# A fused perceiver layer: GpSimd's powers and half of a normalisation moved, rotated residues, probabilities turned together, one routing spread

### Which function is being tuned?

```
x = x + xattn(LN(x), ctx)   # 16 query heads, 4 KV heads, head size 128
    q, k = rope(rms(x wq)), rope(rms(x wk)); k_ctx = rms(ctx wk_ctx)
    keys = [128 context keys, 64 own keys], own ones causal
    softmax(q k / sqrt(128)) v, then wo
x = x + ssm(LN(x))          # selective scan over 64 steps, 16 states, 256 channels
x = x + ffn(LN(x))
    h = rms(.)*ln1; 16-head causal attention over 64 tokens, head size 128, residual
    h = rms(.)*ln2; softmax gate over 16 experts, top 6, renormalised
    sum over experts of cw * ed(silu(eg h) * (eu h)), inner size 176, plus shared expert of 352
```

### Which lines change?

- The inverse roots leave GpSimd: ScalarE computes exp(-0.5 ln(v + eps)) (`inverse_root`), in cross-attention as `logarithms` and `roots` between squares and copies, in the other stages ahead of their first copies.
- GpSimd normalises batch 0 in one instruction; ScalarE keeps batch 1.
- PR becomes one buffer of 2 x 384 columns: [context 0, own 0, own 1, context 1]. `p_turn(s, 0)` makes 2 transposes (context 0), `p_turn(s, 1)` 4: context 1, and the own keys of both batches together. `values(s, 0)` makes one product, `values(s, 1)` three. The own keys' turn is contiguous.
- Roundings and residues are rotated: ScalarE rounds up to two pieces before PT[0]; VectorE and GpSimd form residues of pieces rounded in an earlier step (but for GpSimd's piece 5 and the last), VectorE ahead of q's rope.
- VectorE: `keep_v` comes behind the maxima.
- Experts: routed inner rows are dealt so that row p of every routed unit is of expert p // 8. One spread serves all 22 routed units; its selection table shrinks from 1408 KB to 64 KB.

```diff
-XA_SPLITS = [([4], [5]), ([6, 7], [8]), ([9], [10]), ([11], [12]), ([13], [14]), ([15], [16]), ([17], [18]), ([], [])]
+XA_ROUNDS = [([5, 6], [7]), ([8, 9], []), ([10, 11], []), ([12, 13], []), ([14, 15], []), ([16, 17], []), ([18], []), ([], [])]
+XA_DVE_RESTS = [[4], [6], [8], [10], [12], [14], [16], []]
+XA_POOL_RESTS = [[5], [7], [9], [11], [13], [15], [17], [18]]
+def inverse_root(act, out, log, var, eps, scale, logged, count):
+    act.activation(log, var, ACT.Ln, bias=eps, scale=scale).then_inc(logged, 1)
+    act.wait_ge(logged, count)
+    return act.activation(out, log, ACT.Exp, scale=-0.5)
...
 ScalarE, project_context(s):
+                logarithms(s, slice(0, 4), 2 * s)
                 act.activation(VC[s % 3][:], kv[:, :, HD:], ACT.Copy).then_inc(J_act[bank], 1)
+                roots(s, slice(0, 4), 2 * s)
 project_kv(s):
                 square(s, 4, J[bank][:, 0:HD]).then_inc(J_act[bank], 1)
+                act.wait_ge(J_act[bank], n + 1)
+                logarithms(s, slice(4, 7), 2 * s + 1)
+                roots(s, slice(4, 7), 2 * s + 1)
 run(s):
                 exps(s, 0)
                 exps(s, 1)
-                normalise(s, 0)
                 normalise(s, 1)
-                for j in XA_SPLITS[s][0]:
+                if s == TILE0_LAST + 1:
+                    first.deviation(act)
+                for j in XA_ROUNDS[s][0]:
                     w.round(act, j)
...
-                act.activation(PT[0][:], T[bank][:, :].rearrange("p (a n) -> p a n", a=2), ACT.Copy).then_inc(T_read[bank], 1)
+                act.activation(PT[0][:, 0, :], T[bank][:, 0:REP * LEN], ACT.Copy).then_inc(T_read[bank], 1)
...
 before the steps:
             project_kv(0)
+            deviation(1)
             w.round(act, 3)
...
             x_split(1)
+            w.round(act, 4)
 VectorE, run(s):
+                for j in XA_DVE_RESTS[s]:
+                    w.rest(dve, j)
                 if s + 2 < XA_STEPS:
                     project_q(s + 2)
-                for j in XA_SPLITS[s][0]:
-                    w.rest(dve, j)
...
-                    project_kv(s + 2)
+                    project_k(s + 2)
                 if s + 1 < XA_STEPS:
                     maxima(s + 1)
+                if s + 2 < XA_STEPS:
+                    keep_v(s + 2)
 GpSimd:
+            def normalise(s):
+                pool.wait_ge(rinv_full[0], s + 1)
+                pool.tensor_tensor(PR[:, :, 0:KEYS], PR[:, :, 0:KEYS], rinv[0][:, :, None].broadcast_to([P, 2, KEYS]), ALU.mult).then_inc(pr_full[0], 1)
             for s in range(XA_STEPS):
+                normalise(s)
+                for j in XA_POOL_RESTS[s]:
+                    w.rest(pool, j)
...
                 if s + 2 < XA_STEPS:
                     norms(s + 2)
-                for j in XA_SPLITS[s][1]:
-                    w.rest(pool, j)
 TensorE, p_turn(s, b):
-                for part, col in ((0, CKEY[b].start), (1, (0, LEN)[b])):
+                for part, col in enumerate(((0,), (KEYS + LEN, CTX))[b]):
 values(s, b), b == 0:
+                    pe.matmul(PO[:, 0, :], VC[s % 3][:, 0, :], PT[0][:, 0, :], start=True, stop=False).then_inc(pv_done[0], 1)
 b == 1:
+                    pe.matmul(PO[:, 0, :], VS[s % 3][:, 0, :], PT[1][:, 1, :], start=False, stop=True)
+                    pe.matmul(PO[:, 1, :], VC[s % 3][:, 1, :], PT[1][:, 0, :], start=True, stop=False)
+                    pe.matmul(PO[:, 1, :], VS[s % 3][:, 1, :], PT[1][:, 1, :], start=False, stop=True).then_inc(pv_done[1], 1)
 scan, ScalarE:
             diagonals(0)
+            second.deviation(act)
             first.keep_u(act, M[0], UT[0])
 experts, TensorE:
-                if i + 1 < UNITS and routed(i + 1):
-                    spread(i + 1)
+                if i + 1 == FREE_UNITS:
+                    spread()
```

More of the change, by code:

```diff
@@ L37 @@
 EARLY, LATE = THREE[:2], THREE[2:]
+EPS_LN, EPS_RMS, EPS_BOTH = (slice(j, j + 1) for j in range(3))
 NG, REP = 4, 4
@@ L449, in normalise @@
                 act.wait_ge(rinv_full[b], s + 1)
+                keys = slice(b * KEYS, (b + 1) * KEYS)
                 for pair in range(2):
-                    done = act.activation(PR[b][:, pair, :], PR[b][:, pair, :], ACT.Copy, scale=rinv[b][:, pair:pair + 1])
+                    done = act.activation(PR[:, pair, keys], PR[:, pair, keys], ACT.Copy, scale=rinv[b][:, pair:pair + 1])
                 done.then_inc(pr_full[b], 1)
@@ L488, in run @@
                     first.keep(act, scan_banks[0])
-                for j in XA_SPLITS[s][1]:
+                for j in XA_ROUNDS[s][1]:
                     w.round(act, j)
+            act.wait_ge(tables["eps_set"], 1)
+            deviation(0)
             w.round(act, 0)
@@ L653, in _ @@
             project_context(0)
-            project_kv(0)
+            project_k(0)
+            keep_v(0)
             moments(1)
@@ L661, in _ @@
             project_context(1)
-            project_kv(1)
+            project_k(1)
+            keep_v(1)
             maxima(0)
@@ L726, in _ @@
                     pool.dma_start(tables[table][:], d[source]).then_inc(tables["converted_in"], 16)
-                if s == TILE0_LAST + 1:
-                    first.deviation(pool)
                 if s + 2 < XA_STEPS:
                     norms(s + 2)
-                for j in XA_SPLITS[s][1]:
-                    w.rest(pool, j)
         @block.tensor
@@ L1046, in _ @@
         def _(pool):
-            second.constants(pool)
-            second.deviation(pool)
             for q in range(ON_POOL):
@@ L1491, in _ @@
         def _(dve):
[L1492 removed]
+            dve.wait_ge(rr_full, 1)
             for t in range(NT):
@@ L1689, in units @@
     def units(routed, shared):
-        rows = np.concatenate([routed.reshape(ROWS, DIM), shared, np.zeros((UNITS * P - ROWS - SHARED, DIM), np.float32)])
-        return rows.reshape(UNITS, P, DIM)
+        spread = routed.reshape(P, ROUTED, DIM).transpose(1, 0, 2)
+        rest = np.concatenate([shared, np.zeros((UNITS * P - ROWS - SHARED, DIM), np.float32)])
+        return np.concatenate([spread, rest.reshape(UNITS - ROUTED, P, DIM)])
     gate, up = (units(a[f"L0_ffn_e{n}_w"], a[f"L0_ffn_s{n}_w"]).reshape(UNITS, P, KD, P).transpose(0, 3, 2, 1).reshape(UNITS, P, -1) for n in "gu")
```

147 lines of the change are left out of this document (59 added, 88 removed).

### What did one profiled run look like?

How to read it: one execution, slowest core, us unless ns; L and a number is a source line. 1 busy time by engine, 2 the same in 40 slices (tenths; PEclk the granted TensorE clock), 3 DMA queues, 4 the chain that set the end, 5 groups by cost and what they waited for, 6 DMA issues and landing times. The chain is left out here.

```text
span 300.6 us, 5539 instructions; the slowest of 8 cores (296.3 to 300.6 us)
## 1 busy us (share of the span) xinstructions
PE 256.9 (85%) x1838; PEld 226.1 (75%) x1838; DVE 186.2 (62%) x513; ACT 184.5 (61%) x573; POOL 156.8 (52%) x181
## 2 busy tenths in 40 slices
PE   4666897889989697887986899999998699999995
PEld 3445786778778486364455899999998689999994
DVE  2686668767787636378995454455543446677662
ACT  1563886967967765778951266665554276666531
POOL 2399575976876730024332067777566125434342
PEclk9997999999999989799999999999999999999998
DMA  6996851251232111200000110333334315664000
GB/s 158 317 340 237 131 183 20 71 216 42 71 140 77 65 27 43 73 0 0 3 0 0 29 43 10 133 125 106 107 105 143 122 43 166 174 184 122 0 2 35
DMA packets 9531, 29.02 MB, mean 97 GB/s; under 512 B 1040, under 2 KB 2192, under 8 KB 9280
## 3 DMA queue, kind: packets, MB, share of 16 engines
q1 hardware_dynamic: 9024, 26.16, 27.0%
q0 software_dynamic: 336, 2.46, 3.5%
q10 hardware_dynamic: 144, 0.07, 0.1%
HBM read 29.20 MB, written 0.26 MB: 98 GB/s over the span
## 5 line engine op out<-in xcount | busy, mean ns | idle before, releaser
L115 POOL TENSOR_TENSOR w_low<-w_raw,w_high 128x1024 fp32r<-128x1024 f32 (+1 forms) x23 | 51.5, 2238 | 12.4 <-ACT w_high L110 12.0
L110 ACT ACTIVATE w_high<-w_raw 128x1024 fp32r<-128x1024 f32 (+1 forms) x53 | 50.0, 945 | 8.0 <-DMA w_raw<-w_attn_dram 8.0
L115 DVE TENSOR_TENSOR w_low<-w_raw,w_high 128x768 fp32r<-128x768 f32 (+1 forms) x30 | 37.4, 1248 | 8.8 <-ACT w_high L110 8.8
L1575 POOL TENSOR_TENSOR me_HH<-me_hw,me_HH 128x256 fp32r<-128x256 f32 x25 | 22.2, 888 | 37.0 <-ACT me_HH L1477 36.9
L126 PE MATMUL sa_J<-sa_HT,w_high 128*128 128x256 f32 x128 | 24.7, 291 | 0.9 <-DVE sa_HT L1271 0.9
L1030 DVE TENSOR_TENSOR_SCAN ss_state<-ss_decay,ss_BX 128x512 f32<-128x512 f32 x16 | 19.4, 1215 | 6.7 <-ACT ss_decay L987 5.3
L1315 POOL TENSOR_TENSOR sa_PR<-sa_PR,sa_rinv 128x256 f32<-128x256 f32 x16 | 9.8, 612 | 25.1 <-DVE sa_rinv L1248 25.1
L1056 POOL TENSOR_TENSOR ss_cs<-ss_cy 128x256 f32<-128x256 f32 x14 | 10.2, 726 | 23.5 <-DVE ss_cy L1017 23.5
L126 PE MATMUL me_ACC<-w_high,me_HH 128*128 128x256 f32 x100 | 22.2, 285 | 0.2
L1477 ACT ACTIVATE me_HH<-me_hw 128x256 fp32r<-128x256 f32 x25 | 10.4, 418 | 18.1 <-DVE me_hw L1542 17.7
L126 PEld LDWEIGHTS sa_J<-sa_HT,w_high 128*128 128x128 f32 x128 | 19.6, 189 | 1.1 <-DVE sa_HT L1271 1.1
(11 more groups left out here) (252 smaller groups left out, 829.7 us busy)
## 6 DMA issues: line engine op xcount, KB each, us to landing
w_raw<-w_attn_dram SPq DMA_DIRECT2D x28, 512.0 KB, 5.0
w_raw<-w_moe_dram SPq DMA_DIRECT2D x25, 384.0 KB, 3.7
sel_e<-sel_e_dram POOLq DMA_DIRECT2D x1, 1408.0 KB, 7.6
sel_bc<-sel_bc_dram POOLq DMA_DIRECT2D x1, 768.0 KB, 9.1
xa_ctx_raw<-ctxT_dram SPq DMA_DIRECT2D x2, 256.0 KB, 8.9
plain<-plain_dram SPq DMA_DIRECT2D x1, 324.0 KB, 16.9
X<-x_dram SPq DMA_DIRECT2D x2, 128.0 KB, 6.6
xa_tab<-rope_norm_dram SPq DMA_DIRECT2D x1, 256.0 KB, 6.8
```

Of the source, the lines that this page charges most:

```text
L110: act.activation(self.part(HI, j), self.raw(j), ACT.Copy).then_inc(self.rounded, 1)
L115: engine.tensor_tensor(self.part(LO, j), self.raw(j), self.part(HI, j), ALU.subtract).then_inc(self.ready(j)[0], 1)
L1575: pool.tensor_tensor(HH[i % 2][:, LO], hw[i % 2][:], HH[i % 2][:, HI], ALU.subtract).then_inc(hh_full, 1)
```

### What were the times without the change?

| | |
|---|---|
| median of 3 runs | 300.36 us (300.13 to 302.43) |
| the profiled execution's own time | 302.8 us |
| its span on the slowest core (5) | 300.6 us |
| spans of the 8 cores | 296.3 to 300.6 us |
| mean granted TensorE clock | 0.972 to 0.993 of full |
| busy: TensorE, VectorE, ScalarE, GpSimd | 256.9 (85%), 186.2 (62%), 184.5 (61%), 156.8 us (52%) |
| mean DMA rate | 97 GB/s |

### Did it help?

The edit saved 3.3% of the run time.

Before 301.39 us (300.13 to 302.81, 4 runs), after 291.45 us (290.45 to 292.13, 4 runs), alternating on one chip. The ratio is 0.967, 95% interval 0.960 to 0.973: faster, by 8 to 12 us. The forecast was a gain of 13.6 us, to 286.8. The sign is right and the time lies in the range, but a quarter of the gain is missing. Of the 4.65 us between 286.8 and 291.45, 1.0 comes from the starting time: the forecast took its gain from 300.36, and the median of all four runs is 301.39. All ratios here leave out executions in which the cores of a die showed a lower clock and took some per cent longer. The profiled execution of the changed kernel took 291.45 us, with a span of 289.2 on the slowest core, the same core 5 as before.

What follows compares the result with a forecast made beforehand. It took cross-attention to be bound by a loop through all engines and the experts by TensorE. Terms -8.7 -0.7 +0.4 -0.55 -0.6 -2.5 -1.0 sum to -13.6, from 300.36 to 286.8 us; range 283.0 to 293.0.

Steps and rivals of the forecast that it cites:

- The period of 11.15: Cross-attention before the change: 11.15 us from one copy of PO to the next, on a path through several engines.
- ScalarE and TensorE allow about 9.8; I take 9.85: Cross-attention: both engines' sums put the next copy of PO about 9.8 us after the last; 9.85 was taken.
- Steps 1 to 7: Cross-attention's intervals between the eight copies of PO, each forecast to shrink, by 2.6 us in the first.
- The start, -0.7: Up to cross-attention's first step: first exponentials at 29.2 instead of 29.38, and 0.5 less in step 0.
- Self-attention's and the experts' start: Beginnings of these stages: GpSimd's power becomes two small ScalarE activations, -0.55 and -0.6 us.
- The scan's +0.4: Scan stage: a logarithm and an exponential stand before keep_u on ScalarE, and the first decays behind it: +0.4 us.
- Spreads: Experts' loop: one spread of routing weights replaces 22, 21 x 0.12 = -2.5 us; a unit takes 2.11 instead of 2.23.
- The end: End of the experts' stage: hw of the last units no longer waits for a spread, -1.0 us.
- Rival A: Cross-attention: GpSimd's residue gets ahead of VectorE's and holds it; copy of PO at about 11.8, total 297.7 us; chance 0.05.
- Rival B: Cross-attention: ScalarE's chain is longer, small operations waiting 0.25 each and V's copy late; 290.3 us; chance 0.18.
- C: Cross-attention: on top of Rival A, TensorE's idle of over 2 us halves its clock; 308 us, slower; chance 0.03.
- D: Cross-attention: only TensorE's idle before the keys' turn goes, 0.5 a step; step of 10.65, 292 us; chance 0.11.

Runs made afterwards that it cites:

- pt0_first: The changed kernel with ScalarE's copy into PT[0] moved ahead of the step's two roundings; ratio to the kernel before 0.966.
- round_late: The changed kernel with the second rounding of steps 1 to 5 moved behind the copy of PO; ratio to the kernel before 0.966.
- dev_late: The changed kernel with the second tile's deviation at the start moved behind piece 3's rounding and the context's split; ratio to the kernel before 0.966.
- best: The changed kernel with the edits of round_late and dev_late, and piece 4's rounding ahead of the split of x's second tile; 288.84 us, ratio 0.954.
- norm_back: The changed kernel with batch 0's normalisation back on ScalarE, GpSimd going straight to its residue; ratio to the kernel before 0.983.
- rest_behind_q: The changed kernel with VectorE's residue moved behind q's rope; ratio to the kernel before 0.972.

### Where the prediction was right, and where it was wrong

- The period of 11.15 and its path (copy of PO, maxima, exponentials, reciprocals, residue, PT[1]) were read rightly. keep_v is worth 0.62 (forecast 0.61), the exponentials, q_copy and PT[0] stood within 0.05 us of their places.
- "ScalarE and TensorE allow about 9.8; I take 9.85": 10.08. ScalarE's term was right, TensorE's missed a wait. I added up VectorE's PT[1], the keys' turn, the values and the copy of PO, and did not ask which bank q's turn refills: that of PT[0], behind the two roundings. pt0_first and round_late both remove the wait and both shorten the step, by 0.17 and 0.39. The text had counted the second rounding onto ScalarE's path, and did not follow that path into TensorE. In the terms of the sum: "from PT[1] to the keys' turn 0.83" took 1.34 here, and 0.83 again in round_late, where the wait for PT[0] is gone.
- Steps 1 to 7: -2.52, -1.73, -1.08, -1.08, -1.15, -0.37 (shortest core against shortest core), -0.20. Forecast -2.6, -1.9, -1.3, -1.3, -0.8, -0.3, -0.5. The clock fell in step 6 on all eight cores before, and on five after; the other three took 10.70 to 10.72.
- The start, -0.7, was the term furthest off: +0.65 in the mean over the cores of the profiled executions, and over all executions with this start another 0.4 later. "I put that rounding 1 to 3 us later" had the mechanism right and came out just past its bound (3.5 on core 5), and the bounds of 28.2 to 30.8 for the first exponentials held on all cores. Wrong was the value in them: I let the powers that go pay for both. dev_late shows 1.0 for the deviation's place, best another 1.0 for piece 4's rounding. The reference row was also that of one core (29.38), where the kernel before had a low clock; the mean was 28.13.
- Self-attention's and the experts' start (-0.55, -0.6): -0.46, -0.56. The scan's +0.4 was met by +0.40, but by luck, as far as the runs show: the same stretch scatters by 0.6 between kernels in which nothing of it was edited, and the mean over all kernels with the change is +0.9.
- Spreads: a unit takes 2.11 and not 2.23 us as forecast, but the first three units wait for other things, so 21 spreads gave 2.15 (0.10 each). The end gave 0.45 and not 1.0. Its chain (sigmoid product, two products of VectorE, high part, low part, last products) holds no spread, and so stayed.
- Rival A: GpSimd did not get ahead. norm_back and rest_behind_q show that the order decides, and their steps are 0.65 and 0.46 longer. That does not measure the 1.9 that I had worked out for A. In norm_back GpSimd's residue starts 1.2 earlier than A has it, and part of the 0.65 is ScalarE's. In rest_behind_q the residue ends where A has it, but q's rope is already done. Of A's numbers, 8.0 for the end of the residue is borne out (7.93); the step of 11.8 was not run. The Trainium skill, "SBUF — State Buffer", section "SBUF: two separate sides", says that the port pair of VectorE and GpSimd is an exclusive lock for the whole instruction. The trace agrees: in norm_back 2.60 us are a hold of 1.52 and a residue of 1.08.
- Rival B named V's copy, which was late (idle of 1.65), but nobody's end hung on it; its 0.25 for each small operation was too much: from the logarithm to V's copy are 0.18, from the root to q_copy 0.09. Its gain of 10.1 is nearest to the measured one of 9.9, for another reason.
- C did not happen: the clock was 1.00 in steps 1 to 5 on all cores. Nor did D: the step is 10.08 and not 10.65, and its 292, the rival's time nearest to 291.45, is near by luck. But its sign, an idle of TensorE before a turn, was there in another place (0.48 before q's turn, where the kernel before had 0.51 before the keys').
- The signs under "Right" are all there: steps of 10.08, VectorE's residue of 1.44 directly behind the second reciprocal, GpSimd's normalisation done at 72.76, before q's projection ends, one spread, 2.11 us a unit, and no table load on ScalarE between the first and the experts' stage.
- The two transposes of the title were worth nothing to TensorE in either experiment; the halved PT[0] was worth 0.22 a step.

### What carries over to other kernels?

When two engines come out within 0.1 us of each other in a sum, list for every instruction of the second one all that it waits for, buffer refills included: one that stands behind moved work will be the new wait. The worth of an edit can lie in another that it makes possible: ask of each moved operation whether it still arrives in time when one of the others is taken back. And a start that differs from core to core by 2 us has to be read as a mean over the cores, not on the slowest.
